# More filler products on TensorE, in three waits of a four-layer image kernel

**Trace summary.** The page is one execution under the profiler, slowest core; times in us unless marked ns, Lnnn a source line. Parts: engine busy times, 40 slices in busy tenths (PEclk is TensorE's granted clock), DMA queues, the critical chain, the costliest instruction groups (busy, mean ns, idle before and its releaser), DMA issues. The chain is left out here.

```text
span 568.2 us, 7194 instructions; the slowest of 8 cores (556.5 to 568.2 us)
## 1 busy us (share of the span) xinstructions
PE 488.0 (86%) x2683; PEld 365.7 (64%) x2683; DVE 300.4 (53%) x607; ACT 160.4 (28%) x320; POOL 52.4 (9%) x43
## 2 busy tenths in 40 slices
PE   2899989999999665889999498999879996698973
PEld 1587878767978442349787277775778773394731
DVE  3799799736925423422323155540532465864666
ACT  4411212212111112234202032232112236751275
POOL 6200440000000000143000003000000001100011
PEclk9999989999999898786769655999999997786576
DMA  8700002630445450268602400335884410000002
GB/s 230 255 2 1 0 1 57 164 97 10 114 127 144 123 149 9 84 210 218 260 0 71 100 2 1 132 137 183 173 214 140 126 43 2 1 0 1 0 9 79
DMA packets 33366, 52.13 MB, mean 92 GB/s; under 512 B 2212, under 2 KB 28116, under 8 KB 32404
## 3 DMA queue, kind: packets, MB, share of 16 engines
q1 hardware_dynamic: 28340, 46.06, 28.4%
q10 hardware_dynamic: 4992, 5.60, 3.2%
HBM read 31.77 MB, written 19.89 MB: 91 GB/s over the span
## 5 line engine op out<-in xcount | busy, mean ns | idle before, releaser
L505 PE MATMUL psum<-stream_high,wconv_high 128*98 128x392 f32 (+1 forms) x248 | 81.2, 327 | 0.0
L505 PE MATMUL psum<-stream_low,wconv_high 128*98 128x392 f32 (+1 forms) x248 | 80.4, 324 | 0.0
L505 PE MATMUL psum<-stream_high,wconv_low 128*98 128x392 f32 (+1 forms) x248 | 80.1, 323 | 0.0
L153 PE MATMUL psum<-small_consts 128*128 128x320 f32 x122 | 39.1, 473 | 11.1 <-DMA small_consts<-small_in 11.1
L546 PE MATMUL psum<-band,vt 112*32 112x336 f32 (+6 forms) x312 | 40.2, 643 | 7.8 <-DMA band<-image 7.8
L505 PEld LDWEIGHTS psum<-stream_high,wconv_high 128*98 128x98 f32 x248 | 41.6, 168 | 6.0 <-issue 2.1
L505 PEld LDWEIGHTS psum<-stream_high,wconv_low 128*98 128x98 f32 x248 | 41.6, 168 | 4.0
L505 PEld LDWEIGHTS psum<-stream_low,wconv_high 128*98 128x98 f32 x248 | 41.6, 168 | 3.8
L546 PEld LDWEIGHTS psum<-band,vt 112*32 112x32 f32 x312 | 22.2, 132 | 25.2 <-issue 21.5
L153 PEld LDWEIGHTS psum<-small_consts 128*128 128x128 f32 x122 | 24.4, 206 | 21.7 <-DMA small_consts<-small_in 11.1
L1321 PEld LDWEIGHTS psum<-small_consts,x 96*112 96x112 f32 x112 | 23.8, 305 | 12.0 <-issue 10.2
(11 more groups left out here) (255 smaller groups left out, 863.3 us busy)
## 6 DMA issues: line engine op xcount, KB each, us to landing
band<-image SPq DMA_DIRECT2D x30, 224.0 KB, 4.3
image<-prob SPq DMA_DIRECT2D x12, 392.0 KB, 4.3
turn<-rowf SPq DMA_DIRECT2D x6, 768.0 KB, 3.3
colin<-turn SPq DMA_DIRECT2D x12, 336.0 KB
m<-m_in SPq DMA_DIRECT2D x1, 3584.0 KB, 20.2
colin<-turn ACTq DMA_DIRECT2D x12, 192.0 KB, 3.3
band<-image SPq DMA_DIRECT2D x12, 176.0 KB, 3.7
turn<-rowf ACTq DMA_DIRECT2D x5, 384.0 KB, 5.8
```

Of the source, the lines that this page charges most:

```text
L153: nc.tensor.matmul(out[:, 0:WARM_COLS], s.k["ident"][:, :], s.small_consts[:, 0:WARM_COLS], start=True, stop=True)
L505: last = nc.tensor.matmul(ps(key)[0:2 * TAPS, 0:2 * pairs * QV], wconv[w][:, first:first + 2 * TAPS], rows if pairs == QC else rows[:, :, ...
```

**Timings so far.**

| what | value |
|---|---|
| median of 3 runs | 568.03 us (567.88 to 569.83) |
| profiled execution | 570.13 us |
| its span on the slowest core (core 5) | 568.2 us |
| spans of the 8 cores | 556.5 to 568.2 us |
| PE / DVE / ACT busy on core 5 | 86% / 53% / 28% |
| clock and PE busy on core 5, 313 to 321 us (end of the reload wait) | 0.76, 0.00 of 8 us |
| 321 to 345 us (projection of layer 1 and layer norm) | 0.50, 23.85 of 24 us |
| 486 to 491 us (feed-forward of layer 2) | 1.00, 2.21 of 5 us |
| 491 to 495 us (its last two chunks) | 0.52, 2.51 of 4 us |
| 495 to 501 us (layer norm after it) | 0.50, 6.00 of 6 us |
| 501 to 512 us (layer norm and Gram matrix) | 0.98, 10.35 of 11 us |
| 512 to 516 us (the four small products) | 0.88, 1.86 of 4 us |
| 516 to 540 us (projection of layer 3 and layer norm) | 0.50, 24.00 of 24 us |

**Task.**

```python
def _L1_conv_ref(x, ...):
    ...
    out = (jnp.einsum('bnc,bmn->bmc', feature, sim) + centers_feature) / (mask.sum(-1, keepdims=True) + 1.0)
    out = jnp.einsum('bmc,bmn->bnc', out, sim)
    ...
    out = conv1x1(out, W2, b2)
    return out

def _L2_ffn_ref(x, W1, b1, W2, b2):     # 8-bit float products, 16-bit float sums
    ...
    h = jax.nn.relu(_qlinear(x, W1, b1))
    y = _qlinear(h, W2, b2)
    return y

def _L3_attn_ref(x, Wqkv, bqkv, Wff, bff):
    ...
    attn = jnp.einsum('bhnd,bhmd->bhnm', q, k) * D ** (-0.5)
    y = jnp.einsum('bhnm,bhmd->bhnd', attn, v)
    y = y.transpose(0, 2, 1, 3).reshape(B, N, E)
    return y @ Wff + bff

    x = x + _L0_conv_ref(_gn(x), ...)
    x = x + _L1_conv_ref(_gn(x), ...)
    t = _to_tokens(x)
    t = t + _L2_attn_ref(_ln_t(t), ...)
    t = t + _L2_ffn_ref(_ln_t(t), L2_ffn_W1, L2_ffn_b1, L2_ffn_W2, L2_ffn_b2)
    t = t + _L3_attn_ref(_ln_t(t), L3_attn_Wqkv, L3_attn_bqkv, L3_attn_Wff, L3_attn_bff)
    t = t + _L3_ffn_ref(_ln_t(t), L3_ffn_W1, L3_ffn_b1, L3_ffn_W2, L3_ffn_b2)
```

**Change tried.** The fillers in the wait for the reloaded clusters grow from 10 to 25. Each of the last three of the four small products gets one filler ahead of its wait, and one stands ahead of the first "attend" product. In the feed-forward that a layer norm follows (layer 2 only), two fillers stand ahead of the wait for each of the last two chunks; for that, the wait for the PSUM bank comes before the waits for data.

```diff
-SPREAD_WAIT, TURN_WAIT = 10, 14
+SPREAD_WAIT, TURN_WAIT = 25, 14
+PRODUCT_WAIT, LAST_WAIT = 1, 2
...
                 for c in range(NCH):
                     if c + 2 < NCH:
                         ff1(c + 2)
+                    take(pe, ("ff2", c))
+                    if norm_follows and c + 2 >= NCH:
+                        stay_warm(nc, s, ps(("ff2", c)), LAST_WAIT)
                     pe.wait_ge(hq_act, c + 1)
                     pe.wait_ge(hq_dve, c + 1)
                     pe.wait_ge(hq_pool, c + 1)
-                    take(pe, ("ff2", c))
...
                 def product(key, after, rows, lhs, rhs):
+                    take(pe, key)
                     if after:
+                        stay_warm(nc, s, ps(key), PRODUCT_WAIT)
                         moved(pe, after)
-                    take(pe, key)
                     nc.tensor.matmul(ps(key)[0:rows, 0:C], lhs, rhs, start=True,
                                      stop=True).then_inc(filled(key), 1)
...
                 product("all", "kvw", C + 1, k["wq3t"][:, :], kvw[:, :])
+                take(pe, ("attend", 0))
+                stay_warm(nc, s, ps(("attend", 0)), PRODUCT_WAIT)
                 moved(pe, "all")
```

**Outcome.** New time over old: 0.9716, so faster.

| | before | after |
|---|---|---|
| median | 567.95 us (567.21 to 569.83, 4 runs) | 551.95 us (551.33 to 552.48, 4 runs) |
| ratio | | 0.9716, 95% interval 0.9691 to 0.9742 |
| profiled execution | 570.13 us | 551.33 us |
| span of the slowest core | 568.2 us (core 5) | 549.5 us (core 2) |
| spans of all cores, mean | 563.15 us | 545.90 us |

What follows compares the result with a forecast made beforehand. Behind three waits TensorE at clock 0.50 was taken as the bound, VectorE next. For core 5, 7 + 2.5 + 8 - 1 gave about 16.5 us saved, less half a microsecond: 552 us, range 545 to 561.

Steps and rivals of the forecast that it cites:

- Reload: Projection stage behind the reload wait on core 5: 27 us should shrink to about 20, 7 us gained, VectorE becoming the bound.
- The fear that 15 more fillers would end 0.4 us late: Reload wait: fifteen more fillers take 8.5 us at full clock against 8.15 us of wait left, ending some 0.4 us late.
- Feed-forward: Layer norm behind the feed-forward: if the clock holds, eight records take 0.95 instead of 1.65 us, saving 2.5 us.
- Small products, cost: Small products' waits: each filler (0.57 us) outlasts the idle 0.35 us, so four fillers cost 1 us.
- Stage behind the small products: The 28 us up to the last feed-forward lose about 8, down to VectorE's pace, if the clock holds.
- The half microsecond: Taken off the gain in the likeliest case, as the clock may still fall in one of the three places.
- The way to slower: Clock falls despite fillers, running at half speed: reload's end about 9 us late, small products' cost 3 us; slower, chance 0.03.

**Why the prediction was right.**

The prediction was 552 us, in a range of 545 to 561; the kernel takes 551.95 us, against 567.95 us before. The main cause is the one that it named: behind three waits TensorE ran at the lower of its two clocks (granted clock 0.50, 1.2 GHz) and was busy without a gap, so that it set the time; with the waits filled it enters those stretches at the upper clock (1.00, 2.4 GHz). As means over the cores, the stretches shrank by 9.3, 2.8 and 5.7 us, while the waits themselves kept their length. The Trainium skill, in "TensorE: Matmul & The Clock Gate", section "What's actually happening", says that "the default state is throttled, and activity releases the throttle". The traces agree in part: the layer norm behind the small products runs at 1.00 on all cores of the changed kernel and at 0.50 on all cores before; but once the clock had fallen there, TensorE was busy 24.00 of 24 us and it stayed at 0.50, and the measurement decides. That the total came within 0.1 us is luck: three of its terms were off and nearly cancelled. It was also added up for one core, core 5, whose own span fell by 23.2 us (568.2 to 545.0), 4.3 of them before the first projection product, where the mean over the cores moved by 0.4 us; the metric is the slowest core of each execution, and the mean span fell by 17.3 us.

- **Reload: 7 us foreseen, 9.3 us measured (mean of the cores; 10.8 us on core 5, which was the slowest).** The forecast let TensorE's work on core 5, from the first projection product to the end of the layer norm, shrink from 27 to 20 us; it took 16.5. The forecast had the right new bound for the later part: VectorE was busy 7.69 of 8 us there, after a first 8 us in which TensorE was busy throughout at 1.00. The 20 us did not follow from the sample it rested on, a core at 0.93 that issued 47 matmul records in 8 us: the stretch has 98 records, which at that pace take 16.7 us. The fear that 15 more fillers would end 0.4 us late did not come true on core 5, where the data came 0.19 us after the last one; on five cores the projection started directly behind the last filler, but the mean start hardly moved (317.20 and 316.84 us). With the reload fillers alone the kernel took 561.06 us, 7.7 us less than the 568.73 us of the kernel before in the same comparison.
- **Feed-forward: 2.5 us foreseen, 2.8 us measured.** The two fillers ended before each wait did, and layer norm with Gram matrix took 16.42 instead of 19.23 us. Alone they brought 3.3 us by the medians (ratio 0.9948, interval 0.9919 to 0.9976).
- **Small products, cost: 1 us foreseen, 0.0 us measured.** The forecast compared a filler's 0.57 us with the idle 0.35 us. But one small product starts about 0.76 us after the other with and without fillers, and the whole row took 3.05 us against 3.04. The idle 0.35 us begins where the record of a small product ends (0.41 us after its start), and the filler's record starts earlier, 0.19 us after the product's. So what had to be compared was the distance of two starts less 0.19 us: 0.57 us, just the filler's time.
- **Stage behind the small products: 8 us foreseen, 5.7 us measured.** This is the term that was mis-sized most to the other side. It held that the stage shortens down to VectorE's pace, but VectorE was busy only 14.92 of 23 us there. The attention's projection gains nothing from the clock: one of its matmul records takes 1,004 ns at the upper clock and 1,008 at the lower, while a record of the same shape in layer 1 falls from 954 to 539 ns. Its moving operand is read every 56th column; with neighbouring columns in its place (which changes what is computed, not how much) it took 539 ns, and the stage 19.25 instead of 23.82 us in the one execution measured. The step from 29.56 us to there would have been 10.3 us. The Trainium skill, in "Advanced Engine Details and Errata", section "Memory Cachelines", says that reads that stay in one 16-byte line run at full speed and that a new line on each access costs more. The traces agree: a step of 56 elements of 4 bytes is 224 bytes, and the factor here is 1,004 / 539 = 1.86 at the upper clock.
- **The half microsecond for the chance that the clock falls anyway.** With all three groups no core fell in the traced execution, and no mean clock of the other three suggests it. But the chance was real, and for a part alone it cost more than half a microsecond. With the small products' fillers alone the kernel took 567.45 us, the same as before within its interval (ratio 0.9955 to 1.0007): seven cores of the profiled run had the short stage, one fell to 0.50 and took 29.54 us, and the slowest core is what is timed. The three parts alone save 7.7, 1.3 and 3.3 us, 12.3 together, and the whole saves 16.0. The missing 3.7 us are about what the small products' fillers fell short of (1.3 us of the 5.7 that their stage gives when every core holds); that a core falls in each execution of that kernel was seen in one trace only.
- **The way to slower, 580 us,** needed a clock that falls in spite of the fillers, which then run at half speed. In the reload wait none did: 50 records took 13.72 us, 0.27 us each. The core that fell with the small products' fillers alone fell some 3 us behind the last of them, so these cost nothing either.

Sum over the cores: 9.3 + 2.8 + 5.7 less 0.8 in the filter layer is 17.0 us; with the small rests it is the 17.3 us by which the mean span fell.

What stays open: why a core falls behind the small products and another, with the same instructions, does not. How long it had been at the upper clock does not decide it: with the small products' fillers alone, all eight cores came back to 1.00 between 11.1 and 9.8 us before the first small product, the one that fell (10.7 us) earlier than five of the seven that held. Open, too, is whether the feed-forward's fillers help there. Without them the kernel's four runs lay between 549.03 and 558.17 us, with mean clocks by core in two groups (7 of 32 at 0.879 to 0.893, the others at 0.911 or more), six of the seven in the two slower runs; with them in 551.33 to 552.48 us, and no core under 0.908. The two faster of the four do not differ from the whole change. The filter layer's +0.8 us is within what its cores differ from one another (2.4 us after, 3.3 us before) and was not followed up.

**What to carry to other kernels.**

Where a stretch of small products runs at a granted clock of 0.50 with TensorE busy throughout, look at the wait ahead of it: filling the wait cost nothing that could be measured here and was worth the difference between the stretch at half clock and the pace of what holds it next (VectorE, or products that do not gain from the clock), not half of the stretch. Before a stretch is halved on paper, check each kind of product in it at both clocks, since one that reads with a stride may keep its duration. Judge a part of such a change by all cores of several executions: one core that falls takes the gain of the seven others from the metric.

**What the runs showed of the hardware that was not expected.**

- A matmul record of an f32 product of 97 x 448 (there are two for each product) with a contiguous moving operand takes 954 ns at 0.50 and 539 ns at 1.00; with a step of 56 columns it takes 1,008 ns at 0.50 and 1,004 ns at 1.00. At the lower clock the stride costs 6%, at the upper 86%.
- A filler of 0.57 us between two small products that each wait for VectorE leaves the distance of their starts at about 0.76 us.
- Cores that run the same instructions at the same point of the program may differ in whether they keep the clock: 1.00 on core 0 and 0.50 on core 2 from 516 us on, in one execution. Core 2 had been at 1.00 for 3 us of gapless work behind its last filler when it fell.
- Once at 0.50, TensorE stayed there through 24 us of gapless products (busy 24.00 of 24 us, 516 to 540 us on core 5 of the kernel before).
